# Values as the stationary operand in phase two, and three reorderings

## The edit

In phase two the values become the stationary operand and the scores stream past them, so a head's result comes out as 64 value rows by 128 tokens, two heads in the two halves of the partitions. The state products and the products with the summed states (`carry_b`) are split by head, and masks and states are 128 wide in place of 256. The result is then copied by ScalarE and turned to the token layout by eight transposes; the order of attention, values and transposes in the slot changes with it. In phase one `head_sums` moves behind `rotate` and the gate, and the root for `ln_f1` is taken one slot ahead, later in GpSimd's list. In phase two's ranking slots the second `rank_narrow` moves between `products` and `rotate`.

```diff
-        bd1 = sb("bd1", [P, VF])
+        bd1 = sb("bd1", [P, P])
...
             def states_b(k, sl):
                 for c in range(NT - 1):
-                    mm = nc.tensor.matmul(bank(k, c * VF, VF), qkr[:, 1, c, :], vv[sl.buf(1)][:, c, :], start=True,
-                                          stop=True, skip_group_check=True)
+                    for hd in range(H1):
+                        rows, pair = slice(K1 * hd, K1 * (hd + 1)), slice(hd // 2 * P, (hd // 2 + 1) * P)
+                        mm = nc.tensor.matmul(PS[rows, k * BANK + c * P:k * BANK + (c + 1) * P], qkr[:, 1, c, rows],
+                                              vv[sl.buf(1)][:, c, pair], start=True, stop=True, skip_group_check=True)
                 mm.then_inc(s["state"], 1)
 
...
+            def head(hd, c):
+                at = (YB + hd // 2) * BANK + c * P
+                return PS[hd % 2 * V1:(hd % 2 + 1) * V1, at:at + P]
+
+            def carry_b(sl):
+                wait(pe, "state_sum", sl.count(0))
+                for c in range(1, NT):
+                    for hd in range(H1):
+                        rows = slice(hd // 2 * 2 * K1, (hd // 2 + 1) * 2 * K1)
+                        nc.tensor.matmul(head(hd, c), um[rows, c - 1, hd % 2 * V1:(hd % 2 + 1) * V1],
+                                         qkt[rows, 0, c * P:(c + 1) * P], start=(c == 1), stop=False,
+                                         skip_group_check=True)
+
             def attend_b(c, sl):
                 wait(pe, f"msk{c}", sl.count(0))
-                if c == 1:
-                    wait(pe, "state_sum", sl.count(0))
-                at = YB * BANK + c * VF
-                if c:
-                    nc.tensor.matmul(PS[:, at:at + VF], qkt[:, 0, c * P:(c + 1) * P], um[:, c - 1, :], start=True,
-                                     stop=False, skip_group_check=True)
                 for hd in range(H1):
-                    mm = nc.tensor.matmul(PS[:, at + hd * V1:at + (hd + 1) * V1], sc[:, c, hd * P:(hd + 1) * P],
-                                          vv[sl.buf(0)][:, c, hd * V1:(hd + 1) * V1], start=(c == 0 and hd == 0),
-                                          stop=True, skip_group_check=True)
+                    mm = nc.tensor.matmul(head(hd, c), vv[sl.buf(0)][:, c, hd * V1:(hd + 1) * V1],
+                                          sc[:, c, hd * P:(hd + 1) * P], start=False, stop=True,
+                                          skip_group_check=True)
                 mm.then_inc(s["y"] if c == NT - 1 else s[f"av{c}"], 1)
 
...
                 if sl.score:
+                    carry_b(sl)
                     attend_b(0, sl)
+                    attend_b(1, sl)
...
                 if sl.score:
-                    attend_b(1, sl)
                     attend_b(2, sl)
+                    attend_b(3, sl)
                 if sl.prepare:
                     wait(pe, "ln_ret_xt", new)
                     tilewise(tiles(2), xt["p"], w_qkv1[:, 0:P])
                     tilewise(tiles(3), xt["p"], w_qkv1[:, P:2 * P], "qk")
                 if g in ROUND:
                     rank_sum(ROUND[g][0], ROUND[g][1] + 1, X2)
-                if sl.score:
-                    attend_b(3, sl)
+                if sl.prepare:
+                    tilewise(tiles(0, VF), xt["p"], w_qkv1[:, 2 * P:], "v_mm")
                 wait(pe, "ln_mod_xn", old)
                 transpose4("ln_mod", h, X1)
-                if sl.prepare:
-                    tilewise(tiles(0, VF), xt["p"], w_qkv1[:, 2 * P:], "v_mm")
+                if sl.score:
+                    wait(pe, "ycopy", now)
+                    for c in range(NT):
+                        for k in range(2):
+                            at = YB * BANK + c * VF + k * P
+                            mm = nc.tensor.transpose(PS[:, at:at + P], qm[:, k, c * P:(c + 1) * P], ident[:])
+                    mm.then_inc(s["ytok"], 1)
+                if sl.prepare:
                     wait(pe, "ln_mod_xt", old)
                     rank_bank(g)
                     tilewise(tiles(X1, VF), xt["p"], w_g1[:], "g_mm")
...
+                if sl.score:
+                    wait(act, "y", now)
+                    nc.scalar.copy(qm[:].rearrange("p k n -> p (k n)"), PS[:, YB * BANK:(YB + 2) * BANK]) \
+                        .then_inc(s["ycopy"], 1)
                 normalise(old)
                 copy_xt("ln_mod", xt["r"], X1, old)
                 if sl.prepare:
                     values_b(sl)
                 if sl.score:
-                    wait(act, "y", now)
+                    wait(act, "ytok", now)
                     nc.scalar.activation(sq[:], PS[:, YB * BANK:(YB + 2) * BANK], ACT.Square).then_inc(s["sq"], 1)
...
-                if sl.prepare:
-                    root("ln_f1", new)
                 if sl.complete:
                     group_affine(old)
                 if route:
...
                     input_bias(sl, 2)
                 if sl.prepare:
                     root_ret(sl)
+                if sl.ahead:
+                    root("ln_f1", sl.count(2))
...
+            root("ln_f1", 1)
...
-                if sl.score:
-                    head_sums(H0, E0, sl)
                 if sl.prepare:
                     rotate(new)
                     wait(dve, "tanh", new)
                     nc.vector.scalar_tensor_tensor(gate[sl.buf(1)][:, 0:S], th[:, 0:S], 1.0, bank(1),
                                                    ALU.add, ALU.mult).then_inc(s["gate"], 1)
+                if sl.score:
+                    head_sums(H0, E0, sl)
...
                 if sl.prepare:
                     products(2, new)
+                if g in ROUND:
+                    rank_narrow(ROUND[g][0], ROUND[g][1] + 1, X2)
+                if sl.prepare:
                     rotate(new)
                 keep_base(sl.batch(-1), old)
                 if g in HEAD:
                     rank_scale()
-                if g in ROUND:
-                    rank_narrow(ROUND[g][0], ROUND[g][1] + 1, X2)
...
-        "bd1": (i[:, None] // K1 == np.arange(VF)[None, :] // V1).astype(f),
+        "bd1": (i[:, None] // K1 % 2 == i[None, :] // V1).astype(f),
```

More of the change, by code:

```diff
@@ L142, in program @@
         sc = sb("sc", [P, NT, H0 * P])
-        um = sb("um", [P, 3, VF])
+        um = sb("um", [P, 3, P])
         yt = sb("yt", [P, S])
@@ L875, in slot_ab @@
                 root("ln_mod", old)
-                sum_states(VF, new)
+                sum_states(P, new)
             def slot_b(sl):
@@ L1245, in slot_ab @@
                 block_input(1)
-                mask_states(X1, VF, bd1, new)
+                mask_states(X1, P, bd1, new)
             def gate_b(sl):
```

## What the kernel has to compute

```python
x = x + 0.5 * ffn(layernorm(x))
x = x + xpos_retention(layernorm(x))        # 8 heads of 16
x = x + 0.5 * ffn(layernorm(x))
x = x + 0.5 * mod(layernorm(x))             # top 256 of 512 tokens per block
x = x + chunk_retention(layernorm(x))       # 4 heads, keys of 32, values of 64
x = x + 0.5 * mod(layernorm(x))
```

```python
o_intra = einsum('bhij,bhjv->bhiv', attn, v)
o_inter = einsum('bhid,bhdv->bhiv', q * decay, state)
o = (o_intra + o_inter); o = o * rsqrt(mean(o * o) + eps) * gnorm_w * silu(g)
```

## The kernel as it stood

| | |
|---|---|
| time, median of three runs (lowest, highest) | 922.56 us (921.04, 924.0) |
| the profiled execution, its span | 921.78 us, 920.0 us |
| granted TensorE clock, share of full speed | 0.965 |
| busy TensorE matmul, VectorE | 805.7 us (88%), 732.3 us (80%) |
| busy GpSimd, ScalarE | 438.9 us (48%), 394.3 us (43%) |
| chain that ended last | PE 43%, DVE 31%, POOL 13%, ACT 8% |
| one slot of phase one (from one `grstd` L804 in the chain to the next) | 209.16 to 233.52 us: 24.36 us |
| one slot of phase two (from one L304 in the chain to the next) | 639.59 to 664.88 us: 25.29 us |

### One profiled run, no edit

The page is one execution under the profiler, slowest core; times in us unless marked ns, Lnnn a source line. Parts: engine busy times, 40 slices in busy tenths (PEclk is TensorE's granted clock), DMA queues, the critical chain, the costliest instruction groups (busy, mean ns, idle before and its releaser), DMA issues.

```text
span 920.0 us, 17754 instructions
## 1 busy us (share of the span) xinstructions
PE 805.7 (88%) x7107; PEld 660.5 (72%) x7107; DVE 732.3 (80%) x1908; ACT 394.3 (43%) x791; POOL 438.9 (48%) x304
## 2 busy tenths in 40 slices
PE   2567899999999999988899999999999999999750
PEld 1456677787777677766678888788888888788630
DVE  3569889988888999997767787887777788786566
ACT  0223544544554454553544334445445334454322
POOL 1246777777887777765433233333233233332212
PEclk9789999999999999999999999999999999999975
DMA  6000000000000000010000000000000000000113
GB/s 186 23 24 25 24 25 25 24 25 24 25 24 25 24 2 24 2 46 2 1 1 1 1 1 1 1 1 1 1 1 1 1 1 1 1 1 1 46 46 91
DMA packets 27220, 18.00 MB, mean 20 GB/s; under 512 B 5361, under 2 KB 24706, under 8 KB 26882
## 3 DMA queue, kind: packets, MB, share of 16 engines
q1 hardware_dynamic: 25378, 16.15, 5.9%
q10 hardware_dynamic: 1760, 0.72, 0.3%
HBM read 12.67 MB, written 4.19 MB: 18 GB/s over the span
## 4 chain that ended last, share of the span: by engine, by line
PE 43%; DVE 31%; POOL 13%; ACT 8%; issue 3%; SPq 1%; DMA 0%; DVEq 0%; ACTq 0%; POOLq 0%
PE ps L263 9%; PE ps L350 7%; POOL grstd L804 7%; PE ps L341 6%; DVE x L932 4%; DVE sc L954 4%; PE ps L335 4%; PE ps L559 4%; DVE ra L941 3%; DVE st_ln_f L905 3%; DVE rb L942 2%; POOL x2b L859 2%; PE ps L304 2%; PE ps L258 2%; PE ps L332 2%
## 5 line engine op out<-in xcount | busy, mean ns | idle before, releaser
L804 POOL TENSOR_TENSOR grstd<-gve,mhalf 128x32 f32<-128x32 f32 (+1 forms) x32 | 134.7, 4209 | 94.1 <-DVE gve L991 94.1
L341 PE MATMUL ps<-xt_r,w_s 128*128 128x512 f32 x256 | 131.3, 620 | 2.2 <-ACT xt_r L620 1.3
L350 PEld LDWEIGHTS ps<-w_s,hid 128*128 128x128 f32 x1024 | 121.0, 192 | 10.4 <-issue 9.5
L350 PE MATMUL ps<-w_s,hid 128*128 128x128 f32 x1024 | 124.0, 277 | 0.0
L634 ACT ACTIVATE h<-x,nmr,rstd_ln_mod 128x128 f32<-128x128 f32 x128 | 52.7, 482 | 126.2 <-DVE nmr L923 126.2
L624 ACT ACTIVATE hid<-ps,b_s 128x512 f32<-128x512 f32 x128 | 87.2, 714 | 12.3 <-PE ps L341 11.7
L954 DVE TENSOR_TENSOR sc<-ps,tri 128x1024 f32<-128x1024 f32 x64 | 75.4, 1220 | 10.2 <-PE ps L282 9.4
L795 POOL TENSOR_TENSOR rstd_ln_f<-ve_ln_f,mhalf 128x4 f32<-128x4 f32 x32 | 33.4, 1043 | 82.8 <-DVE ve_ln_f L918 82.8
L263 PE MATMUL ps<-w_qkvg,xt_p 128*128 128x128 f32 x512 | 69.9, 289 | 0.8 <-ACT xt_p L620 0.8
L335 PEld LDWEIGHTS ps<-va,sc 128*128 128x128 f32 x512 | 66.8, 194 | 3.8 <-DVE um L968 1.1
L795 POOL TENSOR_TENSOR rstd_ln_mod<-ve_ln_mod,mhalf 128x4 f32<-128x4 f32 x32 | 32.2, 1006 | 76.8 <-DVE ve_ln_mod L918 76.8
(11 more groups left out here) (189 smaller groups left out, 1791.9 us busy)
## 6 DMA issues: line engine op xcount, KB each, us to landing
xin<-in_x SPq DMA_DIRECT2D x16, 256.0 KB, 3.0
xtin<-in_xt SPq DMA_DIRECT2D x16, 256.0 KB, 3.3
out_x<-base SPq DMA_DIRECT2D x16, 256.0 KB, 2.4
rot<-in_rot SPq DMA_DIRECT2D x2, 1024.0 KB, 4.9
w_s<-in_w ACTq DMA_DIRECT2D x2, 256.0 KB, 5.6
w_o<-in_wo ACTq DMA_DIRECT2D x1, 128.0 KB
w_qkv<-in_wv SPq DMA_DIRECT2D x1, 128.0 KB
w_g<-in_wg SPq DMA_DIRECT2D x1, 128.0 KB
```

Of the source, the lines that this page charges most:

```text
L341: nc.tensor.matmul(bank(k), w1_s[:, f, :], xt["r"][:].rearrange("p j n -> p (j n)"), start=True, stop=True).then_inc(s[f"h{f}"], 1)
L350: mm = nc.tensor.matmul(bank(k, j * P, P), hid[:, f, j * P:(j + 1) * P], w2_s[:, f, :], start=False, stop=(f == NF - 1 and j == NT - 1), s ...
L804: nc.gpsimd.tensor_tensor(grstd[:, 0:n], gve[:, 0:n], mhalf[:, 0:n], ALU.pow) \
```

## Forecast, written ahead of the run

TensorE was taken to bound phase two and be nearly full in phase one, beside a GpSimd and VectorE loop. Gains of 18, 4 and 9 us sum to 31: 922.5 less 31 is 891 us, range 876 to 909.

## On the chip

The kernel now needs 2.6% less time.

| | before | after |
|---|---|---|
| time, median (lowest, highest) | 921.8 us (920.66, 924.0) | 896.78 us (895.61, 899.52) |
| ratio, 95% interval | | 0.9741 (0.9711, 0.9771) |
| profiled span | 920.0 us | 893.8 us |
| busy TensorE, VectorE | 805.7, 732.3 us | 781.7, 739.6 us |
| chain that ended last | PE 43%, DVE 31% | DVE 46%, PE 39% |

(The medians here are of four runs each; the table ahead of the prediction has three of the four of the kernel before.) The time fell by 25.0 us.

A forecast was written before the change was run, and what follows sets the result against it.

The forecast's parts named there:

- the 31 us that were counted: Whole kernel: 18 us from phase-two products, 4 from the earlier second narrowing, 9 from phase one, off 922.5 us.
- the pair's 22: Phase two: 18 us from the products over 16 slots and about 4 from the earlier second narrowing.
- phase one's 9: Phase one: TensorE's 0.80 us wait for the rotation goes; 0.6 us counted over 15 slots, 9 us.
- TensorE sets phase two, and two heads at a time cost about 0.06 us an instruction: Phase two: TensorE's own work sets the 25.29 us slot; values, carries and state products fall from 5.95 to 3.3 us.
- The net of the products, less 0.5 us of a new wait for the normalised input, is 1.1 us a slot and 18 in all: Phase two: about 1.6 us net after 1.05 for transposes; 0.5 given back for waiting; 1.1 over 16 slots, 18 us.
- The earlier narrowing removes most of the 6.2 us that the product for the gate waited for the ranking, about 4: Phase two: moving the second narrowing earlier removes most of the gate product's 6.2 us wait, say 4 us.
- the rotation's place: Phase one: with the rotation ahead of the head sums, TensorE's 0.80 us wait for it should go.
- the fear that the head sums behind the gate start the head root late: Phase one: late head sums may delay the head root; in the slower case (chance 0.04) they eat phase one's gain.

## Afterwards

### Why the prediction was right, and where its parts were off

891 us was forecast, and 896.78 measured, inside 876 to 909. **The main cause is the pair of changes in phase two: the products with the values as stationary operand, and the second narrowing of the ranking moved ahead of the rotation's sum.** Without the phase-one part the kernel took 901.57 us, 20.6 of the 25.0 us that were gained (each gain here is against the kernel before as measured beside it). Neither of the two does it alone. The products alone brought 7.8 us (913.1): a plain slot fell from 25.29 to 24.10 us, but the six slots in which the ranking narrows its bound twice took 160.27 us in place of 157.39. The narrowing alone brought 4.8 us (917.4). Of the 31 us that were counted 25.0 came: 20.6 of the pair's 22, and 4 to 7 of phase one's 9.

- *TensorE sets phase two, and two heads at a time cost about 0.06 us an instruction.* Right for the kernel before. 16 value instructions took 1.02 us, 0.064 each, where an instruction with 128 stationary columns took 0.105. With eight instructions in a row into the same half of the partitions they took 1.51 us, so the gain is the two halves working at once. Values, carries and states now take 3.64 us a slot in place of 5.95. The Trainium skill, "TensorEngine Tiling (Array Packing)", section "When to Use Tiling", gives this swap of stationary and streamed side, with twofold column tiling, where the streamed dimension is 64; this case's trace agrees in kind and shows 3.36 to 2.04 us a slot for the values, a factor of 1.65.
- *The net of the products, less 0.5 us of a new wait for the normalised input, is 1.1 us a slot and 18 in all.* The mechanism and the size of the slot were right: the plain slot gained 1.19 and the wait is 0.66 us. On top of the narrowing the products brought 15.8 us (917.4 less 901.57). Part of the difference is the end, which the sum left out.
- *The end.* The last two slots take 2.9 us longer than before. In the last scoring slot the transposes and the square stand ahead of the head norm, VectorE's 16 output instructions too, and TensorE waits 1.64 us for the gated result; when it goes on its clock has fallen. In the stretch of the 16 instructions of the output product the granted clock is 0.56, near the lower of its two levels (1.2 and 2.4 GHz), and they take 3.52 us where the kernel before needed 2.05 at 1.00. Up to the start of that product the last two slots took 31.4 to 31.9 us in all six kernels that have the products, 29.8 in the kernel before and 30.8 with the narrowing alone: up to about 2 us belong to the products and the order that they bring. From there to the end of the span it is 49.7 us, 48.2 to 49.4 in the other five and 48.4 and 48.5 in the two without the products. What the lower clock costs there is not shown: with the early root undone the same instructions took 3.46 us, and from their start to the end of the span it was no longer than before (48.4).

TensorE's timeline of the changed kernel there, and the same group of the kernel before behind it, each with its stretch (start:end, length, busy us of TensorE, its weight loads, VectorE, ScalarE and GpSimd, granted clock, DMA):

```profile
841.93 1.07 PE L559 MATMUL ps<-ident,t 128*128 128x128 f32 x8 [1.64 <-DVE t L1327]
844.10 3.52 PE L570 MATMUL ps<-w_o,gt 128*128 128x128 f32 x16 [1.10 <-ACT gt L777]
```

```profile
844.10:847.60 3.50, 3.50 (x16) 3.32 (x16) 0.00 (x0) 0.00 (x0) 0.00 (x0) 0.56 0.00 0
```

```profile
871.57 2.05 PE L559 MATMUL ps<-w_o,gt 128*128 128x128 f32 x16 [1.10 <-ACT gt L760]
```

```profile
871.57:873.60 2.03, 2.03 (x16) 1.85 (x16) 0.00 (x0) 0.00 (x0) 0.00 (x0) 1.00 0.00 0
```

- *The earlier narrowing removes most of the 6.2 us that the product for the gate waited for the ranking, about 4.* By itself 4.8, so the term was right for the kernel before. What the prediction did not see is that the terms do not add up independently. With the products alone that wait was 10.8 us: in such a slot the gate product starts 11.3 to 11.7 us behind the output product, as it did before (11.5 to 11.8), because VectorE's work fills that stretch; with the narrowing as well it is 9.5 to 9.9. The narrowing is worth 12.8 us on top of the products (20.6 less 7.8), and its smaller term, 4, was the condition for the larger one, 18.
- *Phase one gains 0.6 us in each of 15 slots, 9 in all, since TensorE no longer waits 0.8 us for the rotation.* The size per plain slot was right, 0.66, and the step from there to 15 slots failed. It held in seven plain slots. In the five ranking slots VectorE was busy for 120.8 of 127.2 us already before, nothing is gained by freeing TensorE, and VectorE now waits for the tanh in front of the gate (0.95 us in one, 3.0 in all): their sum rose from 127.21 to 129.96 us. The twelve slots together gained 1.9 us. Ahead of them the ramp gained 4.16, which was not in the sum; its end scatters by up to 2.9 us between kernels with the same phase one (112.18 and 115.08 us), so it is not shown how much of that is the change's. The whole phase-one part is worth 4 to 7 us (4.2 by the ratios 0.9787 and 0.9741 of the time before, 6.6 by the two profiled spans).
- *The cause in phase one.* The prediction took TensorE for nearly full, let a loop of GpSimd and VectorE run alongside, and put the gain on the rotation's place. That step was wrong: in the kernel before the chain through a plain slot runs through GpSimd's head root (5.40 us), the roots behind it and VectorE, so TensorE's 0.8 us were slack. The early root, for which nothing was counted apart, shortens that loop. With the head sums put back and the early root kept a plain slot took 24.00 us, and only then did the chain run through TensorE and the rotation; the later head sums bring 0.30 more. With the root put back the kernel took 907.62 us and a plain slot 24.68, worse than before the change. In plain slots the fear that the head sums behind the gate start the head root late came true only without the early root. That the size of the plain slot was right is luck in part: two causes made it, and one was counted.

### What to carry to other kernels

Here a product whose streamed side was 64 wide and whose stationary side was 128 was better turned round, since two of them could be sent alternately into the two halves of the partitions; count the transposes back, and look for the next wait in the same slot. When an engine's list gets shorter, each wait for another engine in it gets longer by up to as much: move what ends those waits earlier in the same change, and judge the two together, since here 7.8 and 4.8 us alone were 20.6 us in one. A gain per slot is multiplied only by the slots that have the same limit; here slots in which the other engine was full gained nothing, or lost. And a wait of a busy engine is worth something only if the chain of waits runs through it.

### What the runs showed of the hardware that was not expected

VectorE and GpSimd held each other up for nearly whole instructions. In the changed kernel's phase one the rotation's sum and the root of `ln_f2` begin within 0.2 us of each other; the root takes 1.92 us, where the one for `ln_f1` in the same slot takes 1.01. VectorE's and GpSimd's rows of that moment:

```profile
247.41 1.22 DVE L970 TENSOR_TENSOR qkr<-ra,rb 128x1024 f32<-128x1024 f32 x1
```

```profile
244.94 1.01 POOL L816 TENSOR_TENSOR rstd_ln_f<-ve_ln_f,mhalf 128x4 f32<-128x4 f32 x1 [2.29 <-DVE ve_ln_f L940]
...
247.57 1.92 POOL L816 TENSOR_TENSOR rstd_ln_f<-ve_ln_f,mhalf 128x4 f32<-128x4 f32 x1 [1.62 <-DVE ve_ln_f L940]
```

The root ends 0.86 us after VectorE's sum does. It is the same the other way: with the products alone, the sum of the rotation in a ranking slot took 1.82 us while GpSimd's router product ran, and ended 1.08 us after that product. The Trainium skill, "SBUF — State Buffer", section "SBUF: two separate sides", calls the pair of ports that the two engines share an exclusive lock, held for a whole instruction; these rows agree. In phase one almost nothing was lost by it: the product that adds the bias behind that root fell from 1983 to 1264 ns on average, since before the change the rotation's sum (231.17 to 232.39 us) stood in the way of that product (231.49 to 233.53); root and product, which both stand in the chain of waits, took 3.0 us before and 3.2 after. In phase two it did cost something with the products alone: the rotation's sum stood in the ranking slots' chain, and took 0.6 us more there than in the kernel before.
